# Sorting the edges of a graph and projecting its nodes in one program part, VectorE and TensorE taking a step of one and a block of the other in turn

## The diff under test

The sort and the projection become one function and one block. VectorE carries out the projection's work of `PACE` = 1.25 node blocks after each linked step of the sort, before it waits for that step, and bursts of 4 to 12 node blocks (`TRIP`, `FETCH`) where the sort waits for TensorE or for a DMA; the rest follows at the end. TensorE goes through the 392 node blocks in order and does the sort's transposes behind the blocks at which VectorE asked for them. Four buffers of the sort lie on others, the sort has two banks of PSUM (7 before), and the product has two (4 before). The DMAs of the sorted edges and of the walls are issued from GpSimd. The clearing of `k.rows` moves from GpSimd, during the projection, to VectorE, at the start of the first GAT layer. The loops of VectorE and TensorE over the node blocks are written out.

```diff
-def sort_edges(nc, k, src, dst, graphs):
+class Beside:
+
+
+    def __init__(self, one):
+        self.one, self.n, self.due, self.pace = one, 0, 0.0, 0.0
+
+    def more(self, n):
+        for _ in range(min(n, NBK - self.n)):
+            self.one(self.n)
+            self.n += 1
+
+    def step(self):
+        self.due += self.pace
+        self.more(int(self.due))
+        self.due -= int(self.due)
+
+
+TRIP = 4
+FETCH = 12
+PACE = 1.25
+RP = 4
+
+
+def sort_and_project(nc, k, src, dst, graphs, x, table):
...
-        word = s.sb("word", [P, NG * BC, P], I32)
-        word_sign = s.sb("word_sign", [P, NG * BC, P], I32)
-        local = s.sb("local", [P, NG, BC, P])
-        index = s.sb("index", [P, NG, BC, P])
+        word, word_sign = (lower[:, :, i * P:(i + 1) * P].bitcast(I32) for i in range(2))
+        local, index = (window[:, :, i * P:(i + 1) * P].rearrange("p (g i) c -> p g i c", g=NG) for i in (1, 2))
         beyond = s.sb("beyond", [P, NG * BC])
         both = s.sb("both", [P, NG, BC, WALL + 1])
-        p_there, p_back = s.ps("p_there", [P, 512]), s.ps("p_back", [P, 512])
-        p_count, p_flags = s.ps("p_count", [P, 512]), s.ps("p_flags", [P, 512])
-        p_local, p_index = s.ps("p_local", [P, 512]), s.ps("p_index", [P, 512])
-        p_next = s.ps("p_next", [P, 512])
+        p_cross = [s.ps(f"p_cross{i}", [P, 512]) for i in range(2)]
+        p_there, p_back = p_cross
+        p_count = p_flags = p_cross[0]
+        xin = s.sb("xin", [P, RP, BATCH, F])
+        stats = s.sb("stats", [P, RP, BATCH, 6])
+        mv = s.sb("mv", [P, RP, BATCH, 2])
+        rstd = s.sb("rstd", [P, RP, BATCH])
+        move = s.sb("move", [P, RP, BATCH])
+        hidden = s.sb("hidden", [P, RP, F])
+        hidden_t = s.sb("hidden_t", [P, RP, 2, P])
+        rows_out = s.sb("rows_out", [P, 2, BATCH, ROW])
+        p_turned = [s.ps(f"p_turned{i}", [P, 512]) for i in range(RP)]
+        p_product = [s.ps(f"p_product{i}", [P, 512]) for i in range(2)]
+        stats_ready, variances, roots, inverted, scaled, hid, hid_turned, hid_copied, multiplied, taken = (s.sem(n) for n in (
+            "stats_ready", "variances", "roots", "inverted", "scaled", "hid", "hid_turned", "hid_copied", "multiplied",
+            "taken"))
+        x_loaded = [s.sem(f"x_loaded{i}") for i in range(RP)]
+        table_stored = [s.sem(f"table_stored{i}") for i in range(2)]
+        there_at, back_at, dealt_at, count_at, flags_at = {}, {}, {}, [], []
...
-            sp.wait_ge(sorted_, 1)
-            for g, graph in enumerate(graphs):
-                sp.dma_start(graph.edges[0:2 * P, :].rearrange("(p r) c -> p (r c)", r=2), pair[0][:, g, :]).then_inc(listed, 16)
-                sp.dma_start(graph.edges[2 * P:2 * P + 2, :], none[0:2, 0:P]).then_inc(listed, 16)
-            sp.wait_ge(walled, 1)
-            for g, graph in enumerate(graphs):
-                sp.dma_start(graph.walls[0:3 * P, :].rearrange("(i p) c -> p i c", p=P),
-                             both[:, g, 0:3, 0:WALL]).then_inc(stored, 16)
-                sp.dma_start(graph.walls[3 * P:NBK, :], both[0:NBK - 3 * P, g, 3, 0:WALL]).then_inc(stored, 16)
-            sp.wait_ge(stored, 64)
+
+            def load(a, last=False):
+                sp.wait_ge(hid, a.i * BATCH)
+                load_nodes(sp, x, xin[:, a.s], a.i, x_loaded[a.s], last)
+
+            def store(a):
+                sp.wait_ge(taken, (a.i + 1) * BATCH + 1)
+                sp.dma_start(table[bass.ds(a.i * (BATCH * P), BATCH * P), :].rearrange("(b p) f -> p b f", p=P),
+                             rows_out[:, a.q]).then_inc(table_stored[a.q], 16)
+
...
+            pool.wait_ge(counted, 10)
+            pool.wait_ge(sorted_, 1)
+            for g, graph in enumerate(graphs):
+                pool.dma_start(graph.edges[0:2 * P, :].rearrange("(p r) c -> p (r c)", r=2), pair[0][:, g, :]).then_inc(listed, 16)
+                pool.dma_start(graph.edges[2 * P:2 * P + 2, :], none[0:2, 0:P]).then_inc(listed, 16)
             pool.wait_ge(listed, 64)
-            pool.wait_ge(counted, 10)
...
-            ch = Chain(dve, chain)
+            def copy_hidden(n):
+                dve.wait_ge(hid_turned, n + RP)
+
+                dve.wait_ge(multiplied, n)
+                dve.tensor_copy(hidden_t[:, n % RP].rearrange("p c n -> p (c n)"), p_turned[n % RP][:, 0:F]).then_inc(hid_copied, 1)
+
+            def statistics(n):
+                i, b = n // BATCH, n % BATCH
+                if b == 0:
+                    dve.wait_ge(x_loaded[i % RP], (i // RP + 1) * 32)
+                dve.bn_stats(stats[:, i % RP, b, :], xin[:, i % RP, b, :]).then_inc(stats_ready, 1)
+
+            def variance(i):
+                dve.wait_ge(stats_ready, (i + 1) * BATCH + i)
+
+                dve.sem_inc(passed, 1)
+                for b in range(BATCH):
+                    last = dve.bn_aggr(mv[:, i % RP, b, :], stats[:, i % RP, b, :])
+                last.then_inc(stats_ready, 1)
+                dve.wait_ge(stats_ready, (i + 1) * (BATCH + 1))
+                dve.tensor_scalar(rstd[:, i % RP], mv[:, i % RP, :, 1], EPS, None, ALU.add).then_inc(variances, 1)
+
+            def scale(i):
+                dve.wait_ge(roots, i + 1)
+                dve.reciprocal(rstd[:, i % RP], rstd[:, i % RP]).then_inc(inverted, 1)
+                dve.wait_ge(inverted, i + 1)
+                dve.scalar_tensor_tensor(out=move[:, i % RP], in0=mv[:, i % RP, :, 0], scalar=-1.0, in1=rstd[:, i % RP],
+                                         op0=ALU.mult, op1=ALU.mult).then_inc(scaled, 1)
+
+            def block_of_nodes(n):
+                if n + 1 < NBK:
+                    copy_hidden(n + 1)
+                if n % BATCH == 1 and n // BATCH + 1 < NBATCH:
+                    scale(n // BATCH + 1)
+                if n + 2 * BATCH < NBK:
+                    statistics(n + 2 * BATCH)
+                if n % BATCH == BATCH - 1 and n // BATCH + 2 < NBATCH:
+                    variance(n // BATCH + 2)
+
+            beside = Beside(block_of_nodes)
+
+            class Steps(Chain):
+                def link(self, ins):
+                    at = self.done(ins)
+                    beside.step()
+                    self.eng.wait_ge(self.sem, at)
+
+            ch = Steps(dve, chain)
...
+            for i in range(2):
+                for b in range(BATCH):
+                    statistics(i * BATCH + b)
+                variance(i)
+            scale(0)
+            dve.sem_inc(hid_copied, RP - 1)
+            copy_hidden(0)
+            beside.pace = PACE
...
+                there_at[level] = beside.n + 1
+                beside.more(TRIP)
...
+                back_at[level] = beside.n + 1
+                beside.more(TRIP)
...
+            count_at.append(beside.n + 1)
+            beside.more(TRIP + 2)
...
+            beside.more(FETCH)
...
+            for t in range(3 * NG):
+                dealt_at[t] = beside.n + 1 + t
             for g, graph in enumerate(graphs):
-                dve.wait_ge(dealt_turned, g + 1)
-                dve.tensor_copy(graph.local[:], p_local[:, 0:NBK])
-                dve.tensor_scalar(graph.far[:], p_next[:, 0:NBK], -FAR, None, ALU.mult)
-                dve.tensor_scalar(graph.last[:], p_next[:, 0:NBK], -1.0, 1.0, ALU.mult, ALU.add)
-                dve.tensor_copy(graph.index[:], p_index[:, 0:NBK]).then_inc(dealt_taken, 1)
-            dve.wait_ge(flags_summed, 1)
-            ch.link(dve.tensor_copy(flags[:], p_flags[:, 0:FLAGS]))
+                for j in range(3):
+                    t = g * 3 + j
+                    from_p = p_cross[t % 2][:, 0:NBK]
+                    beside.more(TRIP if t == 0 else 1)
+                    dve.wait_ge(dealt_turned, t + 1)
...
+            beside.more(NBK)
...
         @block.tensor
         def _(pe):
-            for level in range(1, 8):
+            def turn_hidden(n):
+                pe.wait_ge(hid, n + (1 + (RP - 1) * BATCH))
+
+                pe.wait_ge(hid_copied, n)
+                for c in range(2):
+                    last = nc.tensor.transpose(p_turned[n % RP][:, c * P:(c + 1) * P], hidden[:, n % RP, c * P:(c + 1) * P],
+                                               k.ident[:])
+                last.then_inc(hid_turned, 1)
+
+            def multiply(n):
+                pe.wait_ge(hid_copied, n + RP)
+
+                pe.wait_ge(taken, n)
+                for c in range(2):
+                    last = nc.tensor.matmul(p_product[n % 2][:, 0:WCOLS], hidden_t[:, n % RP, c, :], k.w_gat[:, 0, c, :],
+                                            start=(c == 0), stop=(c == 1))
+                last.then_inc(multiplied, 1)
...
+            pe.sem_inc(hid_turned, RP - 1)
+            pe.sem_inc(multiplied, RP - 1)
+            for n in range(2):
+                turn_hidden(n)
+            for n in range(NBK):
+                if n + 2 < NBK:
+                    turn_hidden(n + 2)
+                multiply(n)
+                for level in range(1, 8):
```

(26 more changed lines are left out.)

## The program it belongs to

```python
def _gat_layer(x, W, al, ar, b, src, dst, apply_act):
    h = (x @ W).reshape(N_NODES, HEADS, HEAD_DIM)
    el = jnp.einsum('nhd,hd->nh', h, al)
    er = jnp.einsum('nhd,hd->nh', h, ar)
    e = jax.nn.leaky_relu(el[src] + er[dst], negative_slope=NEG_SLOPE_ATTN)
    m = jax.ops.segment_max(e, dst, num_segments=N_NODES)
    ex = jnp.exp(e - m[dst])
    s = jax.ops.segment_sum(ex, dst, num_segments=N_NODES)
    msg = h[src] * (ex / s[dst])[:, :, None]
    ...

h = jnp.maximum(_layernorm(x, axis=-1), 0.0)
x = x + _L0_gnn_ref(h, src, dst, ...)   # three GAT layers
h = jnp.maximum(_layernorm(x, axis=-1), 0.0)
x = x + _L1_gnn_ref(h, src, dst, ...)   # q, k, v; softmax over the edges of a node; output product
```

## Where the time went without the edit

| | |
|---|---|
| median of 3 runs | 5673.38 us (5672.97 to 5676.35) |
| the profiled execution's own time | 5672.27 us |
| its span | 5670.2 us |
| TensorE, matmul (PE) | 5069.1 us busy, 89% |
| TensorE, weight load (PEld) | 3575.3 us busy, 63% |
| VectorE (DVE) | 4747.4 us busy, 84% |
| ScalarE (ACT) | 2058.8 us busy, 36% |
| GpSimd (POOL) | 1701.6 us busy, 30% |
| granted TensorE clock, mean | 0.978 of full speed |

### Profiler output for the unedited kernel

One profiled execution on the slowest core, in us unless ns is written; L12 is line 12 of the kernel. 1 busy time (PEld: TensorE's weight loads), 2 busy tenths in 40 slices (PEclk: granted clock), 3 DMA queues, 4 the chain that ended last, 5 costly groups with the idle time before them and its releaser, 6 DMA issues. The chain is left out here.

```text
span 5670.2 us, 110294 instructions
## 1 busy us (share of the span) xinstructions
PE 5069.1 (89%) x24194; PEld 3575.3 (63%) x24194; DVE 4747.4 (84%) x14478; ACT 2058.8 (36%) x6836; POOL 1701.6 (30%) x1603
## 2 busy tenths in 40 slices
PE   0189989999999999997998979999999979999999
PEld 0056667777777777775666645555555546666676
DVE  7667759999988999996888877777777779999998
ACT  0067755555554555551111112222222222222222
POOL 0100015444425444435555520000000033443342
PEclk9999989999999999998999989999999989999999
DMA  0056655554535554546877864555555467777775
GB/s 19 10 190 210 211 170 155 161 159 154 160 121 159 161 159 154 160 139 196 245 238 239 245 189 160 180 183 176 171 175 183 164 218 242 253 250 249 247 248 181
DMA packets 927974, 1032.28 MB, mean 182 GB/s; under 512 B 77344, under 2 KB 845256, under 8 KB 927824
## 3 DMA queue, kind: packets, MB, share of 16 engines
q1 hardware_dynamic: 839504, 898.82, 48.7%
q0 software_dynamic: 88320, 131.95, 7.9%
HBM read 743.14 MB, written 418.35 MB: 205 GB/s over the span
## 5 line engine op out<-in xcount | busy, mean ns | idle before, releaser
L853 POOL DMA_INDIRECT kept_rows<-table,gat_place x784 | 812.4, 1036 | 1393.1 <-DVE gat_mean L934 643.6
L1659 PE MATMUL qkv_product<-w_qkv,qkv_hidden_t 128*128 128x256 f32 (+1 forms) x3136 | 1081.5, 488 | 0.0
L1728 POOL DMA_INDIRECT kept_rows<-kv_table,dot_place x392 | 424.4, 1083 | 1852.3 <-DVE dot_place L1800 1254.3
L1045 PE MATMUL gat_p_next<-kept_w_gat,gat_mean_t 128*128 128x280 f32 x3136 | 881.6, 404 | 0.0
L1659 PEld LDWEIGHTS qkv_product<-w_qkv,qkv_hidden_t 128*128 128x128 f32 x3136 | 566.0, 190 | 232.3 <-issue 188.5
L1045 PEld LDWEIGHTS gat_p_next<-kept_w_gat,gat_mean_t 128*128 128x128 f32 x3136 | 577.2, 190 | 151.5 <-DVE gat_mean_t L941 41.2
L1544 DVE TENSOR_TENSOR qkv_rows<-qkv_product,b_qkv_row 128x256 f32<-128x256 f32 (+1 forms) x784 | 399.9, 552 | 275.2 <-PE qkv_product L1659 272.6
L1184 POOL DMA_INDIRECT kept_rows<-table,gat_place x392 | 428.3, 1093 | 377.7 <-DVE gat_x_rows L1270 180.1
L1027 PE MATMUL gat_p_sum<-kept_rows,gat_onehot 128*128 128x264 f32 x1568 | 504.5, 404 | 20.6 <-DVE kept_rows L918 3.1
L1110 ACT COPY gat_out_rows<-gat_p_next 128x264 f32<-128x264 f32 x784 | 297.4, 379 | 603.8 <-PE gat_p_next L1045 603.0
L1101 ACT ACTIVATE gat_mean_t<-gat_p_mean,kept_b_col 128x128 f32<-128x128 f32 x1568 | 496.0, 373 | 52.1 <-PE gat_p_mean L1036 45.5
(11 more groups left out here) (255 smaller groups left out, 9643.5 us busy)
## 6 DMA issues: line engine op xcount, KB each, us to landing
kept_rows<-table SPq DMA_DIRECT2D x168, 896.0 KB, 5.3
table<-gat_out_rows SPq DMA_DIRECT2D x112, 924.0 KB, 4.3
kv_table<-qkv_rows SPq DMA_DIRECT2D x56, 1792.0 KB, 9.4
table<-first_rows SPq DMA_DIRECT2D x56, 924.0 KB, 4.2
q_table<-qkv_rows SPq DMA_DIRECT2D x56, 924.0 KB, 4.3
dot_q_rows<-q_table SPq DMA_DIRECT2D x56, 924.0 KB
x<-gat_x_rows SPq DMA_DIRECT2D x56, 896.0 KB, 5.0
dot_own_v<-kv_table SPq DMA_DIRECT2D x56, 896.0 KB, 9.7
```

What stands on the lines that cost most here:

```text
L853: pool.indirect_dma_start(rows[:, a.s, b, 0, :], None, table_in, bass.IndirectOffsetOnAxis(place[:, a.s, b:b + 1], 0), bounds_check=N - 1, ...
L1045: last = nc.tensor.matmul(p_next[q][:, 0:WCOLS], mean_t[:, ring(a, b), c, :], k.w_gat[:, layer + 1, c, :], start=(c == 0), stop=(c == 1))
L1659: last = nc.tensor.matmul(product[m][out][:, 0:cols], hidden_t[:, r, c, :], w[:, c, :], start=(c == 0), stop=(c == 1))
L1728: pool.indirect_dma_start(rows[:, a.s, b, 0:KV], None, kv_table, bass.IndirectOffsetOnAxis(place[:, a.s, b:b + 1], 0), bounds_check=N - 1, ...
```

## Timing with the edit

The edit saved 2.9% of the run time.

| | before | after |
|---|---|---|
| median | 5673.27 us | 5507.01 us |
| lowest to highest of 4 runs | 5672.97 to 5676.35 | 5504.37 to 5512.22 |
| span of the profiled execution | 5670.2 us | 5507.6 us |

The ratio is 0.9707 (95% interval 0.969 to 0.9724): 166.3 us faster.

The account below looks back on a forecast made before the run. VectorE was taken to bound the merged sort and projection, ending at 674 us instead of 804: 130 us gained, less 14 for the clearing, net 116 us. The forecast was 5557 us, between 5520 and 5602 us.

Parts of the forecast that it names:

- the overlap: Sort and projection merged: TensorE's 246 idle us take projection blocks, VectorE's waits take sort steps; 130 us gained.
- Which engine bounds the shared part: Merged sort and projection: VectorE becomes the bound, with 552.7 us of work against TensorE's 511.5 us.
- TensorE's own work: Merged sort and projection: TensorE has 22.3 + 489.2 = 511.5 us of work.
- The sum for VectorE's part: End of the merged sort and projection: 32 + 553 + 45 + 14 + 30 = 674 us instead of 804.
- VectorE's busy time: Merged sort and projection: VectorE's work is the sum of both stages, 198.4 + 354.3 = 552.7 us.
- gaps of 30 ns between some 1,500 instructions: Merged sort and projection: VectorE's separate instructions leave about 30 ns between them, adding 45 us.
- at the start (14 forecast): Start of the merged part: 5.3 us of waiting for GpSimd's memsets and the first loads stay, 14 us.
- The bursts of node blocks where the sort waits for a transpose or for its fetch: Sort's transposes and fetch: about 90 of 392 blocks run at TensorE's 1.25 us pace, not VectorE's 0.9, adding 30 us.
- What is given back by clearing the gathers' buffer on VectorE instead of GpSimd: Ahead of the first layer's gathers: clearing kept_rows on VectorE costs 13.6 us, all of which shows.
- That nothing behind the first gathers moves: Later layers: no term for any change there; the net stays 130 - 14 = 116 us.
- The rival of the forecast, a TensorE clock of half speed in the shared part: Merged part takes some 1,000 us, blocks over 2.5 us, kernel ends near 5,920 us; chance of slower 0.03.

## Looking back

### Why the kernel became faster, and by more than forecast

**The main cause of the outcome is the overlap.** Before, VectorE sorted for 268 us with TensorE 22 us busy, and then TensorE projected for 504 us with VectorE 354 us busy. In one part with their work in turn both are done in 563 us. With the alternation alone taken out of the changed kernel, this part ended 194 us later and the kernel took 5706 instead of 5507 us; all else that the change does to this part (shared loads, early statistics, no border between the stages) was worth 15 us.

**Which engine bounds the shared part: half right.** The forecast said VectorE. With half of the product's matmuls left out the part ended at 573 us, with the statistics over a quarter of the features at 567, against 594. Relieving either engine helps by 21 and 27 us. The two are near balance, and some 20 us are lost where they wait for each other. TensorE's own work was added up nearly right (511.5 us forecast, 502.6 busy).

**The sum for VectorE's part: here the forecast failed.** It put the end of the shared part at 674 us; it was 595, 79 us sooner. Two terms were too large. VectorE's busy time was taken as the sum of the two stages, 553 us; it was 499.7. And 45 us were added for gaps of 30 ns between some 1,500 instructions. There are 1784 of them (440 in the sort and 1344 in the projection before), but with the waits for TensorE, for the fetch and at the start taken off, only 11 us of idle time are left. The other idle time is 33.5 us before the copies (30 forecast), some 12 us at the start (14 forecast) and 7.4 us before the fetch, for which there was no term.

The instructions themselves are hardly shorter (the 392 copies took 166.2 us before, 163.0 after). What changed is how they follow each other. In the sort before, each step of two instructions waits for the one ahead:

```profile
151.66 0.42 DVE L373 TENSOR_TENSOR order_pair<-order_pair 128x256 f32<-128x256 f32 x1
152.01 0.42 DVE L374 TENSOR_TENSOR order_pair<-order_pair 128x256 f32<-128x256 f32 x1
152.46 0.42 DVE L373 TENSOR_TENSOR order_pair<-order_pair 128x256 f32<-128x256 f32 x1
```

After, a copy and the statistics of a block stand between two steps:

```profile
203.29 0.41 DVE L496 TENSOR_TENSOR order_pair<-order_pair 128x256 f32<-128x256 f32 x1
203.61 0.42 DVE L497 TENSOR_TENSOR order_pair<-order_pair 128x256 f32<-128x256 f32 x1
203.95 0.42 DVE L341 COPY order_hidden_t<-order_p_turned 128x256 f32<-128x256 f32 x1
204.28 0.42 DVE L347 BATCH_NORM_STATS2 order_stats<-order_xin 128x6 f32<-128x256 f32 x1
204.62 0.41 DVE L496 TENSOR_TENSOR order_pair<-order_pair 128x256 f32<-128x256 f32 x1
```

An instruction of 0.42 us whose successor has no wait is followed after 0.33 to 0.35 us; one whose result the successor waits for is followed after 0.45 us. A step of the sort took 0.80 us alone (151.66 to 152.46), and a step together with a block takes 1.33 us (203.29 to 204.62), where 0.80 for the step and at least 0.34 + 0.42 for copy and statistics, 1.56, were counted. The alternation doesn't only fill the waits for TensorE; it also hides the 0.1 us and more by which a dependent instruction of VectorE starts later. The sort's chain is not all of it: when each instruction is counted up to the start of the next, the sort's instructions give 21 of the 53 us, the projection's statistics 23, as the copy behind them waited for TensorE before and the next instruction starts 0.33 us after them now, and the copies and small instructions the rest. With the alternation alone taken out, VectorE was busy for 549.1 us again. The Trainium skill says in VectorE: DVE Perf Modes, section The DRAIN you can't avoid, that a next operation that is not held starts earlier, before the pipeline is empty, and the trace agrees: starts 0.33 to 0.35 us apart for 0.42 us. The same section reports copies that took as long with a semaphore after each as with one after the last; here the dependent pairs are 0.1 us and more further apart, and the measurement decides.

**The bursts of node blocks where the sort waits for a transpose or for its fetch: right in size, in part by luck.** The estimate was 30 us of waiting for TensorE in them; the copies waited 33.5 us. By the timeline only 17.6 us of it lie in these bursts; 8.4 us lie in the last 12 blocks, which come behind the sort, and 7.5 us between single steps. The bursts replaced 17.8 us of waiting for the transposes in full and 16.4 of the 23.8 us of the fetch.

**What is given back by clearing the gathers' buffer on VectorE instead of GpSimd: right in size, in part by luck.** 13.6 us were forecast, and the first logits of the first GAT layer come 14.3 us later behind the projection than before. It is made up otherwise: four memsets of 3.14 us with 0.95 us between them, 15.4 us in all, and a gather that is then waited for 3 us less; the other 1.9 us are spread over the rest.

**That nothing behind the first gathers moves: wrong.** The forecast had no term for the later layers. The last one, with the same instructions, took 33.7 us more. VectorE stands still once a turn of its loop, for 3.84 us on average instead of 2.98. The longer stalls themselves are 10 us of it (12 times 0.86 us); what is left, 23 us, goes with TensorE's granted clock, which was at 0.50 for 141.4 us of the layer instead of 63.0. That split is worked out from the traces and wasn't tried by itself.

The cause is where the loop lies among VectorE's instructions, which the change moved. 64 idle semaphore increments at the start of VectorE's program brought the stalls to 3.18 us and that layer from 1129 to 1100 us, and the kernel to 5489 us; 256 brought 3.86 us and 1134 us; and with the alternation taken out, at an unchanged number of VectorE's instructions, they were 3.89 us and 1130 us. In each stall the trace has a packet of the DMA queue that carries instructions, and VectorE went on 1.6 to 1.9 us after its end. And in the kernel before, 64 increments brought stalls of 3.0 to 4.0 us into the first two GAT layers, with 135 such packets there instead of 16. So, by these records, VectorE waits for the fetching of instructions, and the place of the loop sets how long. Why one place costs 0.9 us more a turn than another isn't shown. The Trainium skill says in Runtime: NRT & Kernel Launch, section Instruction fetch mechanics, that instructions are fetched in blocks of 256, and that a taken branch to a block that isn't there has to wait for it. The stalls and the packets in them agree with the second; the shifts by 64 and 256 agree with the first, but don't tell 256 from a part of it such as 128.

**The rival of the forecast, a TensorE clock of half speed in the shared part, didn't come:** it was granted 0.99.

So the net by the spans is 209 us from the shared part, less 14 for the memsets and 34 for the last layer, and 1 us between: 163 us, and 166 by the medians. The forecast was 79 us too low for the shared part and had nothing for the 34 us behind it, so its miss of 50 us is smaller than its error in the shared part. Without the longer stalls the change would be worth about 200 us (an estimate, 166 and 34); with the 64 increments the changed kernel was 184 us ahead of the one before.

### What to carry to other kernels

A chain of dependent VectorE instructions and a stage that TensorE bounds are good partners: put a piece of independent VectorE work behind each step before its wait, and price the merged stage by start-to-start distances of instructions without waits, not by the busy times of the two stages and a gap for each instruction. Relieve each engine in turn to see whether the mix is in balance. When a change moves many instructions of an engine, compare the untouched loops and the packets of the instruction queue as well, and before 1 or 2% are put down to an idea, run the kernel with some dozens of idle instructions ahead.

### What the runs showed of the hardware that was not expected

- 64 semaphore increments, run while VectorE waits anyway, made the kernel before 137.6 us slower (5811.4 against 5673.8) and the changed one 17.7 us faster (5489.3 against 5507.0). In the first, the loops of two GAT layers got a stall of 3.0 to 4.0 us a turn, with 135 packets of the instruction queue in these layers instead of 16.
- In all 120 stalls of this kind in the traces a packet of the instruction queue was moved, and VectorE went on 1.6 to 1.9 us after its end.
- The stall at the end of a loop's turn can set the clock: in the last layer of the changed kernel the grant fell to 0.50 behind all 12 waits of TensorE, 1.9 to 3.1 us long, where 15 matmuls take the 5 us that 27 to 29 take at 1.00; in the kernel before it fell behind 5 of 12, 1.0 to 1.8 us long.
- 256 semaphore increments in a row on VectorE, where it had waited 5.3 us for GpSimd, made that idle time 23 us and its later work 18 us later.
